# Last stage of a five-stage network: numbers split inside the next tile's search, 12 one-hots on ScalarE, norms clamped last in a tile

## The diff under test

Five things are done in the last stage. ScalarE makes 12 of the `lo` one-hots in place of 8. On ScalarE they stand ahead of `powers` and `move_s`, behind `move_q`. VectorE's split of the numbers into `lo` and `hi` (`parts`) goes from the start of `hots` into `best`, behind the first FIND_INDEX8 group; TensorE's turn and ScalarE's move of the numbers (`turn_i`, `move_i`) become parts of their own, and those of the weights come after the turned queries. `norms` (a clamp on VectorE) goes behind `rank`, and the roots that follow it move to the next pass. On GpSimd both refinements stand ahead of `blocks`, and `numbers` waits for the one-hots of the tile before.

```diff
--- before.py
+++ after.py
@@ -1199,7 +1199,7 @@
     HC = H // CH * SLOTS
     F = CH * P
     LO, HI = 32, 4
-    BY_ACT = (24, 32)
+    BY_ACT = (20, 32)
     SPLIT = 2
     UPSCALE = 4096.0
     G, TG = 4, 32
@@ -1240,7 +1240,7 @@
         ps_in, ps_k = ps[:, 7, :], ps[:, 7, 0:4 * PK]
         S = ctx.enter_context(semaphores(nc, "pr_", """consts_in k_step k_norm k_root k_ready k_T k_blk x_in xr_in x_var x_rstd x_norm x_T x_Tc
              q_mm q_sq q_rough q_rstd q_norm q_T q_Tc q_sqT sims norms n_max n_rough n_rstd s_ready s_taken sv_ready si_ready sif_ready svs_ready one_ready
-             cand_ready candi_ready cand_exp ranked fi_masked fi_ready cm_ready best_exp w_masked w_add w_sum w_ready fi_T w_T fi_c w_part lo_ready apart_step hots_act onehots
+             cand_ready candi_ready cand_exp ranked fi_masked fi_ready cm_ready best_exp w_masked w_add w_sum w_ready fi_T w_T fi_c w_part lo_ready hi_ready apart_step hots_act onehots
              scat wE_ready inner gelu g_ready out_mm o_ready stored f_step t_step h_step a_step1 a_step2 p_step0 p_step1 p_step2 w_step w_whole whole"""))
         HEAD, LOOP, LAST = -2, 2, 62
 
@@ -1383,6 +1383,7 @@
                 def numbers(t):
 
                     pool.wait_ge(S["si_ready"], t + 1)
+                    after(pool, S["onehots"], t)
                     nc.gpsimd.tensor_tensor(gate_q[:, :], one[:, :], one[:, :], ALU.add)
                     nc.gpsimd.tensor_copy(sif[:, :, :], si[:, :, :]).then_inc(S["sif_ready"], 1)
                     pool.wait_ge(S["sif_ready"], t + 1)
@@ -1406,16 +1407,16 @@
                     if has(i, -1):
                         experts(i - 1)
                         weights(i - 1)
+                    if has(i, 1):
+                        root_q(i + 1)
+                    if has(i, 0):
+                        root_n(i)
                     if has(i, -2):
                         blocks(i - 2, k)
-                    if has(i, 1):
-                        root_q(i + 1)
                     if has(i, 2):
                         root_x(i + 2)
                     if has(i, 0):
                         sums(i)
-                    if has(i, 1):
-                        root_n(i + 1)
                     if has(i, 0):
                         numbers(i)
                 nc.gpsimd.memset(c15[:, :], 1.5)
@@ -1466,13 +1467,15 @@
                         last = nc.tensor.matmul(ps_n[:, 4 * j:4 * j + 4], qsT[:, j, :], blk[:, :], start=True, stop=True)
                     last.then_inc(S["norms"], 1)
 
-                def turn_w(t):
+                def turn_i(t):
                     pe.wait_ge(S["fi_ready"], t + 1)
                     after(pe, S["fi_c"], t)
                     for j in range(CH):
                         last = nc.tensor.transpose(ps_iT[:, j * P:(j + 1) * P],
                                                    fis[:, 4 * j:4 * j + 4, :].rearrange("p a b -> p (a b)"), ident[:, :])
                     last.then_inc(S["fi_T"], 1)
+
+                def turn_w(t):
                     pe.wait_ge(S["w_ready"], t + 1)
                     after(pe, S["onehots"], t)
                     for j in range(CH):
@@ -1513,9 +1516,12 @@
                         turn_x(i + 1)
                         queries(i + 1)
                     if has(i, -1):
+                        turn_i(i - 1)
+                    if has(i, 1):
+                        turn_q(i + 1)
+                    if has(i, -1):
                         turn_w(i - 1)
                     if has(i, 1):
-                        turn_q(i + 1)
                         scores(i + 1)
                     if has(i, -2):
                         output(i - 2)
@@ -1581,10 +1587,13 @@
                     a.wait_ge(S["n_max"], t + 1)
                     rsqrt(nrm[:, :], nln[:, :], nsum[:, :], 2, t).then_inc(S["n_rough"], 1)
 
+                def move_i(t):
+                    a.wait_ge(S["fi_T"], t + 1)
+                    after(a, S["hi_ready"], t)
+                    nc.scalar.activation(fi[:, :], ps_iT, ACT.Copy, scale=1.0 / TAKEN).then_inc(S["fi_c"], 1)
+
                 def move_w(t):
-                    a.wait_ge(S["fi_T"], t + 1)
                     after(a, S["onehots"], t)
-                    nc.scalar.activation(fi[:, :], ps_iT, ACT.Copy, scale=1.0 / TAKEN).then_inc(S["fi_c"], 1)
                     a.wait_ge(S["w_T"], t + 1)
                     nc.scalar.activation(w2[:, 0, :], ps_wT, ACT.Copy, scale=UPSCALE / TAKEN).then_inc(S["w_part"], 1)
 
@@ -1620,19 +1629,20 @@
                     if has(i, 1):
                         move_x(i + 1)
                         squares(i + 1)
+                    if has(i, 0):
+                        root_n(i)
+                    if has(i, -1):
+                        move_i(i - 1)
+                    if has(i, 1):
+                        scale_q(i + 1)
+                        move_q(i + 1)
                     if has(i, -1):
                         move_w(i - 1)
-                    if has(i, 1):
-                        scale_q(i + 1)
-                        move_q(i + 1)
+                        one_hots(i - 1)
                     if has(i, 0):
                         powers(i)
                     if has(i, 1):
                         move_s(i + 1)
-                    if has(i, -1):
-                        one_hots(i - 1)
-                    if has(i, 1):
-                        root_n(i + 1)
                     if has(i, 0):
                         gelus(i, k)
                         powers_best(i)
@@ -1671,7 +1681,7 @@
                 v.wait_ge(S["k_T"], 1)
                 nc.vector.tensor_copy(kblk[:, :], ps_k).then_inc(S["k_blk"], 1)
 
-                PF, PT, PH = 3, 11, 2
+                PF, PT, PH = 3, 11, 1
 
                 def gate(st, column):
 
@@ -1707,6 +1717,8 @@
                     gate(st, 2)
                     for r in range(R):
                         nc.vector.max_index(si[:, r, 0:8], sv[:, r, 0:8], s[:, r, :])
+                    if has(t, -1):
+                        parts(t - 1)
                     for r in range(R):
                         last = nc.vector.match_replace(sw[:, r, :], sv[:, r, 0:8], s[:, r, :], TAKEN)
                     last.then_inc(S["s_taken"], 1)
@@ -1753,13 +1765,17 @@
                     v.wait_ge(S["w_add"], t + 1)
                     nc.vector.reciprocal(wsum[:, :], wsum[:, :]).then_inc(S["w_sum"], 1)
 
+                def parts(t):
+                    v.wait_ge(S["fi_c"], t + 1)
+
+                    after(v, S["hots_act"], t)
+                    nc.vector.tensor_scalar(lo[:, :], fi[:, :], LO - 1, None, ALU.bitwise_and).then_inc(S["lo_ready"], 1)
+                    nc.vector.tensor_scalar(hi[:, :], fi[:, :], 5, None, ALU.logical_shift_right).then_inc(S["hi_ready"], 1)
+
                 def hots(t):
                     h = Steps(v, S["h_step"], PH * t)
-                    v.wait_ge(S["fi_c"], t + 1)
-
-                    after(v, S["hots_act"], t)
-                    nc.vector.tensor_scalar(lo[:, :], fi[:, :], LO - 1, None, ALU.bitwise_and).then_inc(S["lo_ready"], 1)
-                    h.link(nc.vector.tensor_scalar(hi[:, :], fi[:, :], 5, None, ALU.logical_shift_right))
+                    v.wait_ge(S["hi_ready"], t + 1)
+                    after(v, S["scat"], t)
                     for e in range(HI):
                         nc.vector.tensor_scalar(oh_hi[:, e, :], hi[:, :], float(e), None, ALU.is_equal)
                     for e in range(BY_ACT[0]):
@@ -1791,14 +1807,16 @@
                         norm_x(i + 2)
                     if has(i, 0):
                         best(i)
+                    elif has(i, -1):
+                        parts(i - 1)
                     if has(i, -1):
                         hots(i - 1)
                     if has(i, -2):
                         finish(i - 2)
-                    if has(i, 1):
-                        norms(i + 1)
                     if has(i, 0):
                         rank(i)
+                    if has(i, 1):
+                        norms(i + 1)
                     if has(i, 2):
                         apply_x(i + 2)
                 skewed(v, body)
```

More of the change, by code:

```diff
@@ L1622, in body @@
                         squares(i + 1)
+                    if has(i, 0):
+                        root_n(i)
                     if has(i, -1):
-                        move_w(i - 1)
+                        move_i(i - 1)
                     if has(i, 1):
@@ L1627, in body @@
                         move_q(i + 1)
+                    if has(i, -1):
+                        move_w(i - 1)
+                        one_hots(i - 1)
                     if has(i, 0):
@@ L1754, in total @@
                     nc.vector.reciprocal(wsum[:, :], wsum[:, :]).then_inc(S["w_sum"], 1)
-                def hots(t):
-                    h = Steps(v, S["h_step"], PH * t)
+                def parts(t):
                     v.wait_ge(S["fi_c"], t + 1)
@@ L1761, in hots @@
```

(10 more changed lines are left out.)

## The computation

```python
q = (hidden_states @ Wq.T + bq).reshape(b, s, H, QD)
...
q = (q - mu) / jnp.sqrt(var + 1e-05) * ln_g + ln_b
q0, q1 = (q[..., :HALF], q[..., HALF:])
s0 = jnp.einsum('bshq,eq->bshe', _l2norm(q0), _l2norm(keys0))
s1 = jnp.einsum('bshq,eq->bshe', _l2norm(q1), _l2norm(keys1))
sc0, ix0 = jax.lax.top_k(s0, K)
sc1, ix1 = jax.lax.top_k(s1, K)
cs = (sc0[..., :, None] + sc1[..., None, :]).reshape(b, s, H, K * K)
ci = (ix0[..., :, None] + ix1[..., None, :]).reshape(b, s, H, K * K)
fs, pos = jax.lax.top_k(cs, K)
fi = jnp.take_along_axis(ci, pos, axis=-1)
w = jax.nn.softmax(fs, axis=-1)
...
inner = jnp.einsum('bsd,bshkd->bshk', hidden_states, down)
act = jax.nn.gelu(inner, approximate=False)
out = jnp.einsum('bshk,bshko->bso', act * w, up)
```

## Where the time went without the edit

| what | value |
|---|---|
| median of three runs | 3571.57 us (3570.07 to 3572.4) |
| the profiled execution | 3575.14 us, span 3573.5 us |
| VectorE (DVE) busy, whole span | 2621.2 us (73%) |
| ScalarE (ACT) busy | 1449.2 us (41%) |
| GpSimd (POOL) busy | 1704.6 us (48%) |
| TensorE (PE) busy, mean granted clock | 2256.8 us (63%), 0.652 |
| last stage, 2300 to 2600 us: DVE, ACT, POOL, PE busy | 276.02, 174.09, 164.42, 179.22 us |

### Profiler output for the unedited kernel

The page is one execution under the profiler, slowest core; times in us unless marked ns, Lnnn a source line. Parts: engine busy times, 40 slices in busy tenths (PEclk is TensorE's granted clock), DMA queues, the critical chain, the costliest instruction groups (busy, mean ns, idle before and its releaser), DMA issues.

```text
span 3573.5 us, 86637 instructions
## 1 busy us (share of the span) xinstructions
PE 2256.8 (63%) x25233; PEld 1725.1 (48%) x25233; DVE 2621.2 (73%) x18238; ACT 1449.2 (41%) x4282; POOL 1704.6 (48%) x4040
## 2 busy tenths in 40 slices
PE   9996777588676455553566555665566565566654
PEld 3443665478565344442444444444444444444443
DVE  0004999555111498885999999999999999999997
ACT  0001212131111233342655555555555555555554
POOL 0001444233588555553555555555555555555554
PEclk9998888697788655565555555555555555555555
DMA  8771222221233111010000000000000000000000
GB/s 326 292 293 46 67 69 69 69 67 55 51 69 74 28 32 31 27 31 24 8 7 7 7 7 7 7 7 7 8 7 7 7 7 7 7 7 7 7 8 7
DMA packets 164121, 166.69 MB, mean 47 GB/s; under 512 B 42981, under 2 KB 148759, under 8 KB 159961
## 3 DMA queue, kind: packets, MB, share of 16 engines
q1 hardware_dynamic: 146745, 147.99, 12.5%
q0 software_dynamic: 17312, 17.92, 2.5%
HBM read 130.64 MB, written 35.18 MB: 46 GB/s over the span
## 4 chain that ended last, share of the span: by engine, by line
POOL 16%; ACT 13%; PE 12%; DVE 6%; issue 5%; POOLq 1%; DMA 0%; SPq 0%; DVEq 0%; ACTq 0%
PE pr_ps L1461 6%; ACT pr_apart L1608 5%; POOL pr_gblk L1400 3%; ACT pr_oh_lo L1611 3%; ACT pr_q L1561 3%; PE pr_ps L1492 2%; PE pr_ps L1453 2%; POOL pr_fis L1344 2%; POOL pr_wgs L1344 2%; ACT pr_qT L1567 1%; POOL pr_fis L1354 1%; POOL pr_wgs L1362 1%; ACT pr_s L1577 1%; DVE pr_si L1709 1%; DVE pr_sw L1711 1%
## 5 line engine op out<-in xcount | busy, mean ns | idle before, releaser
L1492 PE MATMUL pr_ps<-pr_w_hi,pr_oh_lo 128*32 128x8 f16 x16640 | 269.0, 205 | 253.7 <-ACT pr_oh_lo L1611 233.7
L1492 PEld LDWEIGHTS pr_ps<-pr_w_hi,pr_oh_lo 128*32 128x32 f16 x16640 | 264.5, 158 | 268.2 <-issue 248.2
L1323 POOL TENSOR_TENSOR pr_nln<-pr_nrm 128x16 f32<-128x16 f32 x65 | 13.9, 214 | 635.0 <-ACT pr_nrm L1541 635.0
L1453 PE MATMUL pr_ps<-pr_ident,pr_q 128*128 128x128 f32 x260 | 72.2, 433 | 334.6 <-ACT pr_q L1561 334.6
L1461 PE MATMUL pr_ps<-pr_kblk,pr_qT 128*128 128x256 f32 x520 | 243.1, 647 | 56.4 <-ACT pr_qT L1567 56.4
L143 PE MATMUL em_ps<-em_x,em_w 128*128 128x512 f32 x576 | 254.6, 601 | 7.3 <-DMA em_x<-in_x_main 7.3
L1461 PEld LDWEIGHTS pr_ps<-pr_kblk,pr_qT 128*128 128x128 f32 x520 | 163.0, 329 | 118.1 <-ACT pr_qT L1567 82.5
L1453 PEld LDWEIGHTS pr_ps<-pr_ident,pr_q 128*128 128x128 f32 x260 | 46.5, 217 | 358.8 <-issue 332.2
L1766 DVE TENSOR_SCALAR pr_oh_lo<-pr_lo 128x256 f16<-128x256 uint16 x1560 | 218.7, 218 | 0.0
L1608 ACT ACTIVATE pr_apart<-pr_lo,pr_minus 128x256 f16<-128x256 uint16 x520 | 213.9, 502 | 0.0
L1709 DVE FIND_INDEX8 pr_si<-pr_sv,pr_s 128x8 uint32<-128x64 f32 x1040 | 203.5, 219 | 0.0
(11 more groups left out here) (321 smaller groups left out, 7365.2 us busy)
## 6 DMA issues: line engine op xcount, KB each, us to landing
em_x<-in_x_main SPq DMA_DIRECT2D x16, 2560.0 KB, 13.5
em_x<-in_x_main SPq DMA_DIRECT2D x16, 1536.0 KB, 7.0
mx_w_e<-in_w_ffn SPq DMA_DIRECT2D x16, 578.0 KB, 3.9
a_x<-h SPq DMA_DIRECT2D x64, 130.0 KB
a_xr<-h SPq DMA_DIRECT2D x64, 130.0 KB
h<-a_h SPq DMA_DIRECT2D x64, 130.0 KB
em_x<-in_x_main SPq DMA_DIRECT2D x16, 512.0 KB, 3.8
h<-em_tok POOLq DMA_DIRECT2D x16, 260.0 KB, 10.0
```

Source lines behind the costliest of these rows:

```text
L1453: last = nc.tensor.transpose(ps_qT[:, j * P:(j + 1) * P], q[:, j * P:(j + 1) * P], ident[:, :])
L1492: last = nc.tensor.matmul(ps_w[g * 32:(g + 1) * 32, u * HI * SPLIT:(u + 1) * HI * SPLIT], oh_lo[:, :, c], w_hi[:, :, :, c].rearrange("p a ...
```

## On the chip

Change in run time: -2.2%.

| | median us | runs | against before, 95% interval |
|---|---|---|---|
| before | 3570.82 | 4 (3565.58 to 3572.4) | |
| changed kernel | 3491.11 | 4 (3489.48 to 3492.75) | 0.9776 (0.9764 to 0.9788) |

The change saves 79.7 us, 1.23 us for each of the 65 tiles. In the steady stretch from 2000 to 3300 us it is more: there VectorE's row statistics follow each other by 28.82 us before and by 27.41 us after, 1.41 us a tile, while the first three passes of the stage gain nothing. The profiled execution's span is 3489.4 us; VectorE is busy 74% of it, ScalarE 46% (41% before).

What follows compares the result with a forecast made beforehand. Two loops were taken to bound the last stage: VectorE's work and a loop through other engines ending in the scatter. 28.9 - 1.75 - 0.56 = 26.6, with 0.6 added 27.2 us a tile; over 65 tiles 3462 us, range 3415 to 3520.

Steps and rivals of the forecast that it cites:

- The waits that go: VectorE's last-stage waits for the scatter (1.40 us a tile) and output matmuls (0.35 us) vanish, 1.75 us in all.
- The one-hots taken off VectorE: In the last stage VectorE loses four one-hots of 0.139 us each, 0.56 us a tile.
- The reason given for the earlier one-hots: ScalarE's one-hots start behind turned queries, not moved scores; queries come some 2 us earlier without GpSimd's 2.22 us of blocks ahead.
- the added wait: At the split behind the first FIND_INDEX8 group, VectorE waits for ScalarE's numbers, estimated at 0.6 us a tile.
- the old offsets: Timing in before's tile: search ends 2602.1, numbers come 2603.0, a 0.4 us root goes ahead; VectorE would stand 1.4 us.

## Afterwards

### Why the prediction was right in its direction and off in its size

The forecast was 3462 us, 1.7 us a tile less; measured were 3491.11 us, 1.23 us a tile less.

**The main cause of the outcome.** Before, ScalarE's one-hots ended the loop that held up the scatter, and VectorE waited 1.40 us a tile for the scatter and 0.35 us for the output matmuls. The change starts those one-hots ahead of the moved scores, so that they end 1.6 us before VectorE's own part of the scatter's inputs (2631.26 against 2632.89 us in one tile), where they ended 3.4 us behind it. Undone alone, with the one-hots behind the moved scores again, the kernel took 3646.31 us: 155.2 us back, more than the whole gain. With the loop off the path, VectorE's work is the price: with the four one-hots back on VectorE alone, the changed kernel took 3527.78 us, 36.7 us more. In the old order the same shift of four one-hots made the kernel 150.3 us slower. The order alone, with before's share of one-hots, saves 45.1 us; the shift of four one-hots pays only in that order. (The 155.2 us hold more than a return to the old loop: with 12 one-hots at the old place the loop runs through the split, which the change put into the search, and VectorE stands 1.14 us a tile there beside 2.31 us for the scatter.) The new place needs the early split as well: ScalarE's one-hots began at 2623.59 in that tile, and VectorE came to the split's old place, ahead of its own one-hots, only at 2627.8. That is read from the trace; the split, the clamp behind `rank` and the order of TensorE's turns were not undone alone, so how the 45.1 us divide among them is open.

**The waits that go: right.** It was said that 1.75 us a tile of waits for the scatter and the output matmuls would vanish. The trace after has neither among VectorE's waits.

**The one-hots taken off VectorE: right.** 0.56 us a tile was forecast; the run that puts them back measured 36.7/65 = 0.56 us.

**The reason given for the earlier one-hots: half right.** It named two, their place ahead of the moved scores and the refinement that no longer stands behind the 2.22 us of blocks on GpSimd. With the blocks put back alone the time was 3499.91 us, so that part is worth 8.8 us; the place of the one-hots is what matters.

**The step that failed: the added wait.** The forecast, in its sum, put a new wait of 0.6 us at the split, where VectorE would stand for the numbers. That wait is zero: the numbers were there 0.9 us early. (The forecast's own working from the tile of before, 0.9 us of lateness and a root of 0.4 us, gives 1.3 us at the old offsets and not the 1.4 us that it started from.) The wait that came stands elsewhere and is twice as long: 58.0/48 = 1.21 us a tile ahead of the row statistics, for rows whose load is issued when the only buffer comes free at the end of VectorE's pass and lands 1.8 us later. Before, that landing lay under the wait for the scatter. So of the 1.75 us that were freed, 1.21 us were spent again. With the statistics moved some 2 us later alone the kernel took 3430.94 us, 60.2 us less than the changed one; the same move in the kernel before left it at 3572.28 us against 3572.91 us. The wait for the rows did not merely hide the one at the split: with the statistics moved, the numbers still came 0.14 us ahead on average, and the split took VectorE only 0.12 us longer.

The sum with the right term is 1.75 + 0.56 - 1.21 = 1.10 us a tile. Between 2000 and 3300 us, where its terms were read, a tile became 1.41 us shorter (28.82 to 27.41 us), so the forecast had also left out about 0.3 us. The traces show them as time of VectorE: the first `hi` one-hots, which stood right behind the split, the reduction of the scatter and the output's addition, which stood behind waits, now start while the instruction ahead of them ends, and take 0.28 us less together. The write of the normalised rows took 0.42 us before and 0.34 us after; why it became shorter was not tested. That the time lies no more than 29 us from the forecast is partly luck, as these 0.3 us make up for half of the 0.61 us by which the new wait was longer than forecast.

The Trainium skill, "DMA: Bandwidth & Descriptors", section "Anatomy of one DMA", gives one transfer on GpSimd's path a fixed part of about 2.0 us and adds bytes over 436 GB/s; for 64 KB an estimate by that page is 2.15 us. The trace, on SyncE's queue and not on that path, shows 1.8 us, and the measurement decides here; either is more than the 0.8 us of work that VectorE had to cover it.

The Trainium skill, "Perfetto Trace Analysis", section "Optimizing Scalar/DVE Operations", says that offloading some work from a saturated VectorE to ScalarE may make sense. The runs agree in the new order (36.7 us) and disagree in the old one (150.3 us slower), because there VectorE was busy 92% of the stage and yet not what set the pace.

### What to carry to other kernels

When a wait is taken away, look at which transfers landed under it: take the time from issue to landing, and the consumer's own work between the release of the buffer and the next use; if the second is shorter, the rest comes back as a wait. Before work is moved off a busy engine, follow the chain that ended last: if the receiving engine is in it and the busy one hardly is, change the order first and the shares second. Where an operation waits for a load, placing it a few instructions later in its queue can take the wait away without a second buffer: here that saved 60.2 us. A second buffer was not tried.

### What the runs showed of the hardware that was not expected

TensorE's granted clock did not stay where it was. In the kernel before its mean was 0.54 to 0.55 of full speed in every stretch of 300 us of the stage, near the lower of its two levels (1.2 of 2.4 GHz), with TensorE busy 178 to 180 us of each. After, the stretches read (us, busy of PE, PEld, DVE, ACT, POOL, granted clock, DMA share, GB/s):

```profile
2000.00:2300.00 300.00, 171.18 (x3297) 138.86 (x3298) 282.19 (x2466) 207.93 (x584) 174.87 (x561) 0.65 0.03 7
2300.00:2600.00 300.00, 181.30 (x3301) 144.18 (x3300) 282.14 (x2464) 207.99 (x582) 174.44 (x561) 0.57 0.03 7
2600.00:2900.00 300.00, 174.86 (x3294) 137.37 (x3292) 282.26 (x2462) 207.72 (x581) 173.09 (x556) 0.58 0.03 7
2900.00:3200.00 300.00, 165.92 (x3296) 133.12 (x3295) 282.30 (x2461) 207.98 (x581) 173.75 (x559) 0.68 0.03 7
```

The scores' matmuls went from 647 to 593 ns with it. TensorE is not what VectorE waits for in the changed kernel, and VectorE's busy time is the same in all four stretches (282.1 to 282.3 us), so the clock explains none of the gain there. What raised it was not tested.
